# Fused attention and gated MLP on one core: VectorE takes 4 of the 64 exponentials of an attention block, and the check of the MLP weights moves from GpSimd to VectorE

**Trace summary.** How to read it: one execution, slowest core, us unless ns; L and a number is a source line. 1 busy time by engine, 2 the same in 40 slices (tenths; PEclk the granted TensorE clock), 3 DMA queues, 4 the chain that set the end, 5 groups by cost and what they waited for, 6 DMA issues and landing times.

```text
span 2711.6 us, 39870 instructions
## 1 busy us (share of the span) xinstructions
PE 2492.8 (92%) x15898; PEld 1035.7 (38%) x15898; DVE 628.9 (23%) x1276; ACT 2103.0 (78%) x2330; POOL 253.6 (9%) x269
## 2 busy tenths in 40 slices
PE   3799999999999999999999999999959999999998
PEld 2222222222222222222222222222217888888887
DVE  7344330000000000000000000000025566565563
ACT  1699999999999999999999999999953223232322
POOL 0000006899300000000000000000000000000000
PEclk8899999999999999999999999999979999999999
DMA  2544446766533333333333233233320011110100
GB/s 94 99 103 94 106 115 136 152 146 141 107 63 61 69 58 65 68 61 67 63 63 68 57 72 67 56 69 62 61 54 8 1 23 23 23 23 0 23 8 17
DMA packets 101197, 179.57 MB, mean 66 GB/s; under 512 B 31344, under 2 KB 56976, under 8 KB 101024
## 3 DMA queue, kind: packets, MB, share of 16 engines
q1 hardware_dynamic: 91168, 154.16, 28.2%
q0 software_dynamic: 9856, 23.07, 3.5%
HBM read 151.68 MB, written 25.49 MB: 65 GB/s over the span
## 4 chain that ended last, share of the span: by engine, by line
ACT 33%; PE 32%; issue 30%; DVE 2%; DMA 1%; SPq 1%; ACTq 1%; DVEq 0%
ACT PB L637 33%; PE PS L893 17%; PE PS L878 4%; PE PS L289 3%; PE PS L280 3%; PE PS L905 2%; PE PS L419 1%; PE PS L415 1%; ACTq L635 1%; DMA xbr<-in_x 0%; DMA KSL<-KSD 0%; PE PS L867 0%; PE PS L424 0%; PE PS L409 0%; PE PS L859 0%
## 5 line engine op out<-in xcount | busy, mean ns | idle before, releaser
L637 ACT ACTIVATE PB<-PS 128x1024 f32<-128x1024 f32 x2048 | 1885.8, 1209 | 40.5 <-PE PS L280 38.7
L289 PE MATMUL PS<-PB,V 128*17 128x512 f32 x8192 | 1079.3, 599 | 0.8 <-DVE accS L658 0.5
L280 PE MATMUL PS<-QSL,KSL 49*128 49x512 f32 x4096 | 750.5, 444 | 138.0 <-DMA KSL<-KSD 17.2
L280 PEld LDWEIGHTS PS<-QSL,KSL 49*128 49x128 f32 x4096 | 305.8, 185 | 1074.1 <-ACT PB L637 1056.2
L658 DVE STREAM_TRANSPOSE accS<-PS 128x512 f32<-128x512 f32 x32 | 22.9, 716 | 1556.8 <-PE PS L289 1556.8
L968 ACT ACTIVATE hfr<-PS,s 128x512 f32<-128x512 f32 x128 | 86.9, 689 | 300.4 <-PE PS L893 300.3
L289 PEld LDWEIGHTS PS<-PB,V 128*17 128x17 f32 x8192 | 135.9, 95 | 372.5 <-issue 357.5
L893 PE MATMUL PS<-hidden_ar,wh1r 128*128 128x512 f32 x1024 | 237.5, 391 | 0.0
L893 PE MATMUL PS<-hidden_br,wh2r 128*128 128x512 f32 x1024 | 235.3, 390 | 0.0
L893 PEld LDWEIGHTS PS<-hidden_br,wh2r 128*128 128x128 f32 x1024 | 191.7, 188 | 39.4
L893 PEld LDWEIGHTS PS<-hidden_ar,wh1r 128*128 128x128 f32 x1024 | 190.6, 188 | 40.2 <-DVE hfr L1057 1.0
(11 more groups left out here) (132 smaller groups left out, 782.0 us busy)
## 6 DMA issues: line engine op xcount, KB each, us to landing
KSL<-KSD SPq DMA_DIRECT2D x256, 256.0 KB
KSL<-KSD SPq DMA_DIRECT2D x256, 128.0 KB
yq<-in_mlp POOLq DMA_DIRECT2D x44, 256.0 KB, 3.5
QSL<-QSD SPq DMA_DIRECT2D x64, 132.0 KB
KSD<-khl SPq DMA_DIRECT2D x64, 128.0 KB
QSD<-qhl SPq DMA_DIRECT2D x32, 256.0 KB
xg<-in_x SPq DMA_DIRECT2D x8, 512.0 KB, 6.6
QSL<-QSD SPq DMA_DIRECT2D x64, 64.0 KB
```

The lines of the kernel that those rows point to most:

```text
L280: ins = pe.matmul(PS[:, 2 * (pair % SLOTS) + e, :], KSL[r, q % 2, s, k * P:(k + 1) * P], QSL[r, b % 2, s, :], start=True, stop=True, tile_ ...
L289: ins = pe.matmul(ACC[i * VW:i * VW + DK + 1, :], V17[:, HT * h + u, c, :], PB[:, (2 * unit + i // 2) % RING, (i % 2) * QW:(i % 2 + 1) * Q ...
L637: act.activation(PB[:, pair % RING, :], PS[:, slot:slot + 2, :].rearrange("p a b -> p (a b)"), ACT.Exp).then_inc(at["probs_ready"], 1)
```

**Old kernel.**

- time, median of 3 runs: 2713.29 us (2712.21 to 2713.61)
- time of the profiled execution: 2713.36 us
- span in its trace: 2711.6 us
- ScalarE busy: 2103.0 us (78%)
- TensorE matmul busy: 2492.8 us (92%)
- VectorE busy: 628.9 us (23%)
- GpSimd busy: 253.6 us (9%)
- first exponential starts: 81.93 us
- last exponential starts: 1997.85 us

**Computes.**

```python
proj = quant4(x) @ ternary_weight(Wqkv_w).T + Wqkv_b
q = proj.reshape(B, N, h, dk).transpose(0, 2, 1, 3)
k = proj.reshape(B, h, N, dk)
v = proj.reshape(B, h, N, dk)
q, k = rotary(q, N), rotary(k, N)
att = jnp.einsum('bhnr,bhmr->bhnm', q @ U, k @ U) / math.sqrt(dk)
y = jax.nn.softmax(att, axis=-1) @ v
x = layernorm(x + quant4(y) @ ternary_weight(Wo_w).T)
h = silu(x @ w1.T * s1) * (x @ w2.T * s2)
h = gelu(h @ h1.T * t1); h = gelu(h @ h2.T * t2)
x = layernorm(x + h @ w3.T * s3)
```

**Patch.** In blocks 7 to 30 the second pair of units 1, 11, 14 and 25 is no longer one of ScalarE's (`LATE_AT`, `LATE`). TensorE makes its scores one head at a time in bank 7 (`late_scores_pe`), VectorE takes the exponential by range reduction and a polynomial (`exponentials_dve`), and the unit's sums are made later, at a place written out by hand: in `LATE_AT` each late unit has three pairs (unit of the block, place) for the scores of head 0, of head 1, and the sums. Place 0 is ahead of a unit's scores, 1 behind its first pair's, 2 behind its setup step, 3 behind its sums. TensorE's order changes for all blocks: it now waits for each exponential by itself before it makes the scores of the pair three further on. The weights' check moves to VectorE (`check_dve`, one piece at each of the 44 units of `CHECK_UNITS`: 25 in block 5, units 166 to 190, and 19 in block 6, units 194 to 212), each piece is loaded once for it, straight into its place, and the 16 pieces of `wh2`, whose memory the new buffers use meanwhile, are loaded again in block 31. ScalarE's first exponential of the first late unit waits for all 44 checks.

```diff
--- before.py
+++ after.py
...
-SETUP_UNITS = max(SETUP_AT) + 4
...
+LATE_AT = {1: ((0, 1), (2, 1), (11, 3)), 11: ((5, 1), (9, 1), (19, 1)), 14: ((12, 3), (17, 1), (26, 0)),
+           25: ((22, 1), (24, 0), (30, 3))}
+LATE_BLOCKS = range(7, NB_ALL - 1)
+LATE = [KT * _b + _u for _b in LATE_BLOCKS for _u in LATE_AT]
+LATE_NUMBER = {_u: _k for _k, _u in enumerate(LATE)}
+PLACES = {}
+for _b in LATE_BLOCKS:
+    for _u, _at in LATE_AT.items():
+        for _what, (_v, _place) in zip((0, 1, "sums"), _at):
+            PLACES.setdefault((KT * _b + _v, _place), []).append((_what, KT * _b + _u))
+ACT_PAIRS = [(_u, _s) for _u in range(NB_ALL * KT) for _s in range(1 if _u in LATE_NUMBER else 2)]
+IN_UNIT = {}
+for _p, (_u, _s) in enumerate(ACT_PAIRS):
+    IN_UNIT.setdefault(_u, []).append(_p)
+IN_RING = list(itertools.accumulate((int(_u not in LATE_NUMBER) for _u in range(NB_ALL * KT)), initial=0))
+CHECK_UNITS = [_u for _u in range(166, 260) if _u % KT not in (0, 1, KT - 1)][:WCHUNKS]
...
+            _, EXP = scope(("below_EXP", [P, (2 * DC + HC) * HID], F32), ("EXP", [P, 7, 2 * QW], F32))
+            late_act, late_dve = [EXP[:, k, :] for k in (0, 1)], [EXP[:, k, :] for k in (2, 3)]
+            ey, et, ee = [EXP[:, k, :] for k in (4, 5, 6)]
...
-        w_count = {True: [16 * n for n in WPIECES], False: [16] * 4}
-        wc_in, pool_step, weights_checked = [sem(f"wc_in{k}") for k in range(2)], sem("pool_step"), sem("weights_checked")
+        w_count = {True: [1, 1, 16 * WPIECES[2], 1], False: [16] * 4}
+        wc_in, dve_w, weights_checked = [sem(f"wc_in{k}") for k in range(2)], sem("dve_w"), sem("weights_checked")
         stored = sem("stored")
+        poly_scores, poly_read, poly_ready, late_free, dve_e = (sem("poly_scores"), sem("poly_read"), sem("poly_ready"),
+                                                                sem("late_free"), sem("dve_e"))
...
+        def first_scores_pe(pe, at, pair):
+            unit, s = ACT_PAIRS[pair]
+            b, kt = divmod(unit, KT)
+            q, k = divmod(unit, KQ)
+            if s == 0 and k == 0:
+                pe.wait_ge(at["k_in"][q % 2], keys_in(at, 0, q))
+            if s == 0 and kt == 0:
+                pe.wait_ge(at["q_in"][b % 2], (b // 2 + 1) * 64)
+            for e in range(2):
+                r = slice(64 * e, 64 * e + at["rows"])
+                ins = pe.matmul(PS[:, 2 * (pair % SLOTS) + e, :], KSL[r, q % 2, s, k * P:(k + 1) * P],
+                                QSL[r, b % 2, s, :], start=True, stop=True, tile_position=(64 * e, 0))
+            ins.then_inc(at["scores_ready"], 1)
...
+        def late_scores_pe(pe, at, unit, e):
+            n = LATE_NUMBER[unit]
+            b = unit // KT
+            q, k = divmod(unit, KQ)
+            pe.wait_ge(at["k_in"][q % 2], keys_in(at, 0, q))
+            if n == 0 and e == 0:
+                pe.wait_ge(setup_read, len(USE))
+            else:
+                pe.wait_ge(poly_read, 2 * n + e)
+            r = slice(64 * e, 64 * e + at["rows"])
+            pe.matmul(MISC, KSL[r, q % 2, 1, k * P:(k + 1) * P], QSL[r, b % 2, 1, :], start=True, stop=True,
+                      tile_position=(64 * e, 0)).then_inc(poly_scores, 1)
+        def first_sums_pe(pe, at, unit):
...
+            c, u = divmod(kt, HT)
+            if unit in LATE_NUMBER:
+                pe.wait_ge(poly_ready, LATE_NUMBER[unit] + 1)
+            pe.wait_ge(at["probs_ready"], IN_UNIT[unit][-1] + 1)
+            for i in range(BL):
+                h = hb * BL + i
+                if unit in LATE_NUMBER:
+                    probs = (late_act, late_dve)[i // 2][LATE_NUMBER[unit] % 2]
+                else:
+                    probs = PB[:, (2 * IN_RING[unit] + i // 2) % RING, :]
+                ins = pe.matmul(ACC[i * VW:i * VW + DK + 1, :], V17[:, HT * h + u, c, :],
+                                probs[:, (i % 2) * QW:(i % 2 + 1) * QW],
+                                start=kt == 0, stop=kt == KT - 1, tile_position=(0, i * VW))
+            ins.then_inc(late_free if unit in LATE_NUMBER else at["probs_free"], 1)
         def first_pe(pe, at):
-            units = NB_ALL * KT
+            def place(unit, n):
+                for what, late in PLACES.get((unit, n), []):
...
+                    if what == "sums":
+                        first_sums_pe(pe, at, late)
+                    else:
+                        late_scores_pe(pe, at, late, what)
             pe.wait_ge(setup_read, len(BEFORE))
             for pair in range(SLOTS):
-                scores_pe(pe, at, 0, pair)
-            for unit in range(units):
-                pe.wait_ge(at["probs_ready"], 2 * unit + 2)
-                for pair in (2 * unit + 3, 2 * unit + 4):
-                    if pair < 2 * units:
-                        scores_pe(pe, at, 0, pair)
+                first_scores_pe(pe, at, pair)
+            for unit in range(NB_ALL * KT):
+                place(unit, 0)
+                for pair in IN_UNIT[unit]:
+                    if pair + SLOTS < len(ACT_PAIRS):
+                        pe.wait_ge(at["probs_ready"], pair + 1)
+                        first_scores_pe(pe, at, pair + SLOTS)
+                    if pair == IN_UNIT[unit][0]:
+                        place(unit, 1)
                 if unit in SETUP_AT:
                     setup_pe(pe, *SETUP_AT[unit])
...
+                place(unit, 2)
                 if unit % KT == 0:
                     pe.wait_ge(at["acc_saved"], unit // KT + 1)
-                sums_pe(pe, at, unit, unit // KT % NBLK)
+                if unit not in LATE_NUMBER:
+                    first_sums_pe(pe, at, unit)
+                place(unit, 3)
         def first_act(act, at):
-            for pair in range(2 * NB_ALL * KT):
+            for pair, (unit, s) in enumerate(ACT_PAIRS):
                 act.wait_ge(at["scores_ready"], pair + 1)
-                if pair >= RING:
-                    act.wait_ge(at["probs_free"], (pair - RING) // 2 + 1)
+                if unit in LATE_NUMBER:
...
+                    if LATE_NUMBER[unit] == 0:
+                        act.wait_ge(weights_checked, WCHUNKS)
+                    if LATE_NUMBER[unit] >= 2:
+                        act.wait_ge(late_free, LATE_NUMBER[unit] - 1)
+                    probs = late_act[LATE_NUMBER[unit] % 2]
+                else:
+                    n = 2 * IN_RING[unit] + s
+                    if n >= RING:
+                        act.wait_ge(at["probs_free"], (n - RING) // 2 + 1)
+                    probs = PB[:, n % RING, :]
                 slot = 2 * (pair % SLOTS)
-                act.activation(PB[:, pair % RING, :], PS[:, slot:slot + 2, :].rearrange("p a b -> p (a b)"),
+                act.activation(probs, PS[:, slot:slot + 2, :].rearrange("p a b -> p (a b)"),
                                ACT.Exp).then_inc(at["probs_ready"], 1)
-                if pair % 2 and (pair - 5) // 2 in SETUP_AT:
-                    setup_act(act, *SETUP_AT[(pair - 5) // 2])
+                if s == 1 and unit - 2 in SETUP_AT:
+                    setup_act(act, *SETUP_AT[unit - 2])
...
+        def exponentials_dve(v, s, unit):
+            k = LATE_NUMBER[unit]
+            for e in range(2):
+                v.wait_ge(poly_scores, 2 * k + e + 1)
+                v.tensor_scalar(ey[:, e * QW:(e + 1) * QW], MISC, LOG2E, -126.0, ALU.mult, ALU.max).then_inc(poly_read, 1)
+            v.wait_ge(poly_read, 2 * k + 2)
+            s.did(v.tensor_scalar(et, ey, 127.0, TO_WHOLE, ALU.min, ALU.add))
+            s.settle()
+            s.did(v.scalar_tensor_tensor(ee, et, TO_WHOLE, ey, ALU.subtract, ALU.subtract))
+            s.settle()
+            s.did(v.tensor_scalar(ey, ee, POW2[5], POW2[4], ALU.mult, ALU.add))
+            s.did(v.tensor_scalar(et.bitcast(I32), et.bitcast(I32), 23, None, ALU.logical_shift_left))
+            s.settle()
+            s.did(v.tensor_tensor(ey, ey, ee, ALU.mult))
+            s.settle()
+            for c in (3, 2, 1):
+                s.did(v.scalar_tensor_tensor(ey, ey, POW2[c], ee, ALU.add, ALU.mult))
+                s.settle()
+            if k >= 2:
+                v.wait_ge(late_free, k - 1)
+            v.scalar_tensor_tensor(late_dve[k % 2], ey, POW2[0], et, ALU.add, ALU.mult).then_inc(poly_ready, 1)
+            v.wait_ge(poly_ready, k + 1)
+        def check_dve(v, s, n):
+            piece, ready = weight_piece(True, n)
+            v.wait_ge(wc_in[n % 2], 16 * (n // 2 + 1))
+            s.did(v.tensor_copy(wc16[0], piece.bitcast(F32)))
+            s.settle()
+            s.did(v.tensor_tensor(wc[0], piece.bitcast(F32), wc16[0], ALU.is_equal))
+            s.settle()
+            s.did(v.tensor_tensor(same[:, :], same[:, :], wc[0], ALU.mult))
+            s.settle()
+            v.nop().then_inc(weights_checked, 1)
+            if n + 1 in itertools.accumulate(WPIECES) and ready is not w_in[True][2]:
+                v.nop().then_inc(ready, 1)
...
         def first_dve(v, s, at):
```

(66 more changed lines are left out.)

**After the run.** The edit saved 1.2% of the run time.

The changed kernel takes 2679.96 us in the median (2678.44 to 2681.72, 4 runs) against 2712.88 beside it: a ratio of 0.9878, 95% interval 0.9866 to 0.9891. That is 33 us faster; 2658 us were forecast, with 2634 to 2694 as the range. The profiled spans are 2679.0 and 2711.6 us.

What follows compares the result with a forecast made beforehand. ScalarE's exponentials, 0.917 us each, were taken to bound the attention, with TensorE 0.19 us of slack a unit. The terms -88 + 7 - 7 + 33 = -55 us on 2713.36 gave 2658 us, range 2634 to 2694.

Steps and rivals of the forecast that it cites:

- the likeliest case: The forecast by itself, chance 0.64: from 2640 us (checks at 2.6, setup -12) to 2678.
- rival 2: Late blocks: TensorE or VectorE sets their pace, 56.5 us a block in place of 55.3, 2687 us; chance 0.21.
- The exponentials taken away: Blocks 7 to 30 lose 4 exponentials each at 0.917 us on ScalarE: -88.0 us, if nothing else stops it.
- TensorE in the late blocks: Blocks 7 to 30: its work fits, 53.6 of 55.0 us, but bunching loses 0.3 us a block: +7 us.
- VectorE in the late blocks: Blocks 7 to 30: four chains and `block_dve` fit, 46.7 of 55 us, last sums 0.8 us to spare; no cost.
- rival 3: Late blocks: VectorE's chain is too long, c = 13.8 us or more, making the kernel slower than before; chance 0.07.
- The finer wait: All blocks, gain counted before 430 us: TensorE may be 0.8 us late instead of 0.46; -7 us, ends -3 and -12.
- the 0.8 us of leeway: New order: TensorE may come 0.8 us late with the next scores before ScalarE has to wait.
- The check of the weights: Blocks 5 and 6: checks with two loads in flight delay block 5's transpose 29 us; with clock and block 6, +33 us.
- What costs nothing: GpSimd's old checks were hidden, `wh2`'s second loads go out one a unit in block 31, the tail is unchanged: no cost.
- Rival 1: Blocks 5 and 6: the checks keep pace with the units, so no 33 us loss: 2625 us; chance 0.08.
- The fit for a transfer: Weight loads: 2.0 us plus bytes over 436 GB/s, 2.6 us for 256 KB; transpose 15 us late, sum 2643.

**Why the prediction was right, point by point.**

The terms, their signs and the place of the stall were right. The size was not: 33 us were won and not 55, and the three misses listed below (16, 7 and -1.5 us) leave 2680 just outside the likeliest case (2640 to 2678). The measured time lies in the wider range because that was drawn to take in rival 2, not because the stall was foreseen at its size.

**The exponentials taken away (-88).** Right. The pitch stayed 0.917 us, and late blocks have 60 of them.

**TensorE in the late blocks (+7).** The mechanism was right, the size was half: +14.4 measured. A block has a gap of 0.22 us at its start (0.2 forecast), of 0.36 at unit 21, and of 0.02 at unit 27. The mis-sized step is the sentence that the sums in unit 19 use its idle gap. They do not fit: a gap of 0.36 us follows at unit 21. Part of it is their place. Between two pairs they break a run of scores in two, and two lone pairs cost 0.86 instead of 0.66 us; moving the sums took 0.14 us off the block. What makes the other 0.22 us no run took apart; a shorter chain on VectorE left it. A single head's scores added 0.23 us rather than 0.30: the unit's sums start 1058.95 - 1058.06 = 0.89 us after its first scores, against 0.66.

```profile
1058.06 0.50 PE L660 MATMUL PS<-QSL,KSL 49*128 49x512 f32 x2
1058.40 0.39 PE L675 MATMUL PS<-QSL,KSL 49*128 49x512 f32 x1
...
1058.95 1.05 PE L690 MATMUL PS<-PB,V 128*17 128x512 f32 x8
```

That is the lower of the two bounds, the MLP's 0.23 and not the pair's 0.33. It adds 1.8 us a block. The rule of the Trainium skill (TensorEngine Tiling (Array Packing), Overview), taken alone, gave a pair's cost for each, 2.6 us, and the trace does not bear that out inside a run of scores.

**VectorE in the late blocks (0).** The operations' times were right to the hundredth: 690 ns for a read from PSUM, 1225 for each operation with two tensors, and the shift took 0.69:

```profile
L758 DVE TENSOR_TENSOR EXP<-EXP 128x1024 f32<-128x1024 f32 x4 | 4.9, 1225 | 0.1
L755 DVE TENSOR_SCALAR EXP<-EXP 128x1024 f32<-128x1024 f32 x4 | 2.8, 694 | 0.1
...
L756 DVE TENSOR_SCALAR EXP<-EXP 128x1024 int32<-128x1024 int32 x4 | 2.7, 685 | 0.0
```

The shorter chain confirmed that there is time to spare, so rival 3 never came near.

**The finer wait (-7).** Right: -6.6 in the changed kernel, -6.0 alone. (The prediction's own terms, 18 x 0.34 + 10 x 0.17, give 7.8; it took 7.) What the prediction left out is its part in the late blocks, where it was only assumed in the 0.8 us of leeway. The coarse wait shows 24 x 1.0 us there, four times its worth in setup.

**The check of the weights (+33).** The place and the chain of waits were right; the sum was 49. Three terms fell short and one was too large. The first is the time of the checks. By the trace the first piece landed at 425.2 us and the transpose came at 505.0, so 25 checks took 79.8 us or 3.2 each, where I had taken 3.3 for 13 of them and 2.7 for 12, 3.0 in the mean. Both paces held: 13 checks were done at 467.4 us, and the last 12 took 2.65 us each from 473.3 us on. What the prediction did not have is the wait between them, for a load that was issued at 466.0 us, while SP was issuing its last key loads, and took 7.2 us to land:

```profile
473.26 0.43 DVE L772 CAST qTb<-wh1r 128x512 bf16<-128x512 f32 x1 [5.84 <-DMA wh1r<-in_mlp]
```

The 11 loads that were issued from 475.7 to 503.3 us, when SP issued none for keys, took 2.9 to 3.1 us each. The mean of all 44 was 4.2, as estimated (4.3).

The second is the parenthesis that setup's 7 us move both times alike: the block moved by 8 us, the first landing by 5, because it took 4.9 us where it had taken 3.3. Together the transpose was 37 us late instead of 29.

The third is block 7, +10.8 where I had +1: block 6's 19 checks ran into long landings, and the first late exponential waited 8.2 us; then TensorE's clock was at half until 581.4 us, and late scores cost another 2.2.

The term that was too large is the clock in block 6. TensorE worked at half clock for 4 us there, not six. ScalarE lost 38.2 us to a transpose that was 37.3 late; with up to 0.8 us of leeway, the clock cost 1 to 2 us there by this estimate, not 3. That the clock's total comes to about the forecast 3 is luck, since the part in block 7 was not foreseen.

The runs with four in flight and without the operations show that landing and operations in series in a ring of two are the cause.

**What costs nothing.** The second loads of `wh2` did not show: from the last exponential on, both kernels take 714 us. The keys for units 24 to 31, asked for later, do not appear in a late block's three gaps; that wait was not tested by itself.

**The rivals.** Rival 1, 2625, was wrong for this kernel. The run with six in flight, other places for the checks and unit 11's later sums reached 2630, which is about that case with the late blocks at their real size. Rival 2 holds in part: 55.6 us lies between the forecast 55.3 and its 56.5. What lies between is TensorE's work in places, not VectorE's chain.

The fit for a transfer, of which the prediction spoke (the Trainium skill, DMA: Bandwidth & Descriptors, the two cost components), would have given 15 us for the stall of block 6. The trace does not agree: the shortest landing of the 44 was again 2.9 us, not 2.6, the mean 4.2, and the transpose came 37 us late.

**What to carry to other kernels.**

Work that is moved to an idle engine brings its waits along: ask what stands behind it in that engine's queue and who waits for that. Here it was a 0.7 us transpose, and 25 checks fed by a ring of two loads in front of it cost 49 us. Four loads in flight won back 30. Six, asked for earlier, with five checks fewer in front of the transpose, won back nearly all. Size a ring by the longest landing beside the kernel's other traffic, not by the median. (This is drawn from the runs above and was not tested by itself.) Six checks take 12.2 us here, more than the longest landing of 11.1, four take 8.1, less than the longest seen with four in flight (9.1 to 10.1). And where an engine that feeds the bound one has a tenth of slack, waits as fine as the data allows decide how much of a moved load is won: the same 96 exponentials, with about the same loss to the checks, gave 33 us with the finer wait and 4 without.

**What the runs showed of the hardware.**

- Landings of equal loads of 256 KB spread from 2.9 to 8.6 us beside key loads. With more in flight each takes longer (mean 4.2 with two, 5.2 with four; up to 11.1 with six), yet the phase gets shorter.
- An integer shift by a constant over 128 x 1024 elements in SBUF takes VectorE 685 ns, the same as a float operation with one tensor (694).
- ScalarE's exponential over 128 x 1024 kept its 0.917 us while VectorE was busy 80% of a late block and read PSUM in it.
- TensorE idle for 37 us was at 1.2 GHz from 472.2 to 509.7 us, and around an idle 8.6 us in block 7 from 567.8 to 581.4. With four in flight and 20 and 24 checks the clock was at half from 473.6 to 480.1 us around an idle 3.7 us (first row below, columns as in the earlier trace rows: 0.50). With six in flight it stayed full from 86.7 us to the end of the attention.

```profile
473.60:480.10 6.50, 4.43 (x20) 0.81 (x20) 5.89 (x12) 2.31 (x3) 0.53 (x1) 0.50 0.69 126
475.67 1.91 PE L690 MATMUL PS<-PB,V 128*17 128x512 f32 x8 [3.72 <-DVE accS L803]
```
